# The narrow period of a feed-forward stage: first of eleven instead of last

## The chip, the cores and the metric

The kernel runs on all 8 cores of one Trainium2 chip, each on half of one of the four sequences (4096 rows and a halo). No core waits for another. The metric is the device time in microseconds of the slowest core; the engines are TensorE (PE), VectorE (DVE), ScalarE (ACT), GpSimd (POOL) and SyncE (SP), and PEld is the loading of weights into TensorE, which overlaps its matmuls.

## The reference

```python
x = x + _layernorm(_L0_attn_ref(_layernorm(x), gate_W, value_W, gamma, beta))
x = x + _layernorm(_L0_ffn_ref(_layernorm(x), w1, conv_w, conv_b, w2))

def _L0_attn_ref(x, gate_W, value_W, gamma, beta):   # x is (4, 8192, 1024)
    v = x @ value_W.T
    stacked = [v] + [roll(v, -s) for s in (-32, -16, -4, -1, 1, 4, 16, 32)]
    gates = sigmoid(x @ gate_W.T)                     # 9 gates of 1024
    out = sum(stacked * gates)
    return layernorm(out) * gamma + beta

def _L0_ffn_ref(x, w1, conv_w, conv_b, w2):           # hidden width 4096
    h = bit_linear(x, w1)              # row-wise 8-bit input, ternary weights
    h = depthwise_conv1d(h, conv_w, conv_b)           # 3 taps along the rows
    h = silu(h)
    return bit_linear(h, w2)           # h quantised by its row's maximum
```

## The kernel before

Each core works through one list of ticks. The first NS ticks are the gated part: one value or gate matmul group of 128 rows each. From tick F0 = NS on the ticks belong to the feed-forward stage; below, tick f is counted from F0. Each engine has its own loop over the ticks, in which an instruction stands at a fixed tick by tables written out by hand (MTR_AT, SBC_AT, HMX_AT, DIAG_AT, QI_AT, AND_AT, Y_AT). An engine works strictly in that order, and semaphores join the engines. The order is therefore by ticks; the times follow from the waits.

The feed-forward goes over the core's 4096 rows in 11 periods, PER, ten of 384 rows and one of 256. A period p has 32 ticks, one for each chunk hc of 128 of the 4096 hidden columns. PT0 holds the first row of each period, NTT its number of row tiles of 128 (3 or 2). In tick f = 32p + hc:

- TensorE does a W1 block, 8 matmuls (L1298) whose width is the period's rows and 2 for the convolution, 386 or 258 columns, into one PSUM bank of W1_BANK. Seven banks serve up to tick 41, five up to tick 56, three from then on. A bank is free once VectorE's second tap of its last user is done.
- ScalarE makes the first tap of the convolution (L1082, out of PSUM into `cv`), VectorE the second (L813) and third (L834); a tick later ScalarE applies SiLU (L1102) and writes the chunk into the ring of 80 chunks hsa, hsb, hsc.
- VectorE keeps each row's maximum of |h|: once in four ticks an AND over four chunks (L916, L920) and a MAX (L927), then a fold (L933, L938) at ticks 36 and 37 of the period.
- TensorE transposes the maximum (L1310, MTR_AT), VectorE reduces it (L943), GpSimd inverts it, VectorE puts the scales on diagonals (L953), and TensorE spreads them over the partitions (L1317, SBC_AT).
- VectorE then quantises the hidden rows in pieces of 8 chunks by 128 rows: a product (L968) in one tick, a cast (L961) in the next (QI_AT).

The second matrix follows LAG = 49 ticks behind: in tick f the W2 block does the 2 x NTT[p] matmuls of 512 columns (L1342) that belong to tick f - 49. A row tile y takes 64 matmuls; then come its statistics (L722, L723, L742), its scale (GpSimd), its way out of PSUM (ScalarE, L1200), and the closing add of the residual (VectorE, L989). For ticks 0 to 48 there is no W2 block, and for the last 49 ticks, 352 to 400, no W1 block.

Eleven tiles of the gated part still run their layer norms inside the feed-forward, one each 20 ticks from tick 55 on (LATE): VectorE's L863, L871, L879, L886 and L896 among the taps. SyncE loads each period's rows, transposed, into k3w[p % 2], and at tick 37 the second weights m2_t (L551), once the SiLU of tick 33 is done.

Of the kernel before, what the change touches and what calls it, by code (L numbers as in the profile page):

```python
# [161 lines left out]


F0 = NS
PER = [384] * 10 + [256]
NP = len(PER)
PT0 = [384 * p for p in range(NP)]
NTT = [n // 128 for n in PER]
LAG = 49
W1T = HC * NP  # L170
# [48 lines left out]
def build_program():  # L219
# [215 lines left out]
    with nc.Block() as block:  # L435
        @block.sync
        def _(E):
# [28 lines left out]
            for tick in range(5, F0 + FT + TAIL):  # L466
# [86 lines left out]
                for p in range(NP):  # L553
                    if tick == (F0 - 12 if p == 0 else F0 + HC * (p - 1) + 2):
                        nr = PER[p] + 16
                        q = max(CHAIN_OF[HALO], CHAIN_OF[min((PT0[p] + nr - 2) // 128, NT - 1)])
                        E.wait_ge(s_kst[0], 16 * (q // 2 + 1))
# [9 lines left out]
                        else:  # L567
                            E.wait_ge(s_w1, HC * (p - 1))
                        E.dma_start_transpose(out=k3w[p % 2][:, :, 0:nr], in_=k3_d[PT0[p]:PT0[p] + nr, :]).then_inc(s_k3w[p % 2], 16)

# [142 lines left out]
        def _(E):  # L713
# [57 lines left out]
            for tick in range(F0 + FT + TAIL):  # L771
# [38 lines left out]
                if 0 <= f < W1T:  # L810
                    hc, n = f % HC, PER[f // HC]
                    E.wait_ge(s_tap, f + 1)
# [17 lines left out]
                if 1 <= f <= W1T:  # L830
                    i = f - 1
                    hc, n = i % HC, PER[i // HC]
                    E.wait_ge(s_st1, i + 1)
# [69 lines left out]
                if f in AND_AT:  # L903
                    p, b = AND_AT[f]
                    n = PER[p]
                    E.wait_ge(s_silu, HC * p + 4 * b + 4)
# [489 lines left out]
```

## Time and profile before

| | |
|---|---|
| median of 3 runs | 2081.6 us (2076.13, 2081.6, 2194.04) |
| the profiled execution's own time | 2075.24 us |
| its span, slowest core | 2073.4 us (cores: 2070.3 to 2073.4) |
| mean granted clock of TensorE | 0.998 to 0.999 |
| TensorE busy | 2026.9 us, 98% |
| VectorE busy | 1519.6 us, 73% |
| ScalarE busy | 1157.7 us, 56% |
| GpSimd busy | 487.3 us, 24% |

The profile is of one execution, on its slowest core; the run of 2194.04 us is one in which cores of a die were granted a lower clock, which the profiled one was not. The share of an engine over the whole span is a mean over two very different parts: the feed-forward begins at about 1150 us, and VectorE works far more densely there than before it.

### The profile page before, as it was taken

Reading aid. Unit: us, or ns where it says so; the run is one execution under the profiler, and the core shown is the slowest. Engines: PE = TensorE matmul, PEld = TensorE weight load, DVE = VectorE, ACT = ScalarE, POOL = GpSimd, SP = SyncE. Lnnn points to the kernel's source line nnn. Section 1 sums busy time; section 2 is a strip of 40 time slices with the busy share of each in tenths; the row PEclk is TensorE's granted clock in tenths of the full one; section 3 lists DMA queues with packets and bytes.
Section 4 is the critical chain, followed back from the end, with each engine's and each line's share of the span. In section 5 each row is a group of like instructions: output and inputs, shape, how many; then the busy total and the mean of one; then the engine's idle time right before and its main releaser. Section 6 shows DMA issues by size and latency. Waiting matters only on the chain.

```text
span 2073.4 us, 35142 instructions; the slowest of 8 cores (2070.3 to 2073.4 us)
## 1 busy us (share of the span) xinstructions
PE 2026.9 (98%) x10374; PEld 998.5 (48%) x10482; DVE 1519.6 (73%) x2280; ACT 1157.7 (56%) x1614; POOL 487.3 (24%) x846
## 2 busy tenths in 40 slices
PE   6999999999999999999999999999999999999998
PEld 2444444444444444444444555545555555555563
DVE  4256565556778652677765889989999899898885
ACT  2322223466666557988875655555555555554441
POOL 2000000133443112432320003332333333321012
PEclk9999999999999999999999999999999999999999
DMA  9878899999989689889987242233123221211112
GB/s 228 222 189 227 232 235 230 265 325 304 315 296 312 201 210 319 281 279 309 301 275 224 78 118 58 70 90 84 56 93 96 73 83 40 80 57 42 42 42 92
DMA packets 167284, 366.56 MB, mean 177 GB/s; under 512 B 69462, under 2 KB 77990, under 8 KB 161720
## 3 DMA queue, kind: packets, MB, share of 16 engines
q1 hardware_dynamic: 132920, 258.11, 41.8%
q10 hardware_dynamic: 32304, 85.24, 11.0%
q0 software_dynamic: 1872, 20.97, 6.6%
q8 instruction: 85, 1.39, 0.3%
q14 instruction: 103, 0.84, 0.1%
HBM read 282.87 MB, written 88.11 MB: 179 GB/s over the span
## 4 chain that ended last, share of the span: by engine, by line
PE 90%; DVE 4%; issue 3%; POOL 1%; ACT 1%; DMA 1%; DVEq 0%; SPq 0%; ACTq 0%; POOLq 0%
PE ps L1281 48%; PE ps L1342 18%; PE ps L1298 18%; PE ps L1267 5%; DVE cv L834 1%; DMA acc<-x_tm 1%; PE ps L1238 1%; ACT cv L1082 1%; PE ps L1277 0%; DVE cv L813 0%; DVE hsb L968 0%; PE ps L1317 0%; PE ps L1222 0%; DVE yt L989 0%; DVE mt L927 0%
## 5 line engine op out<-in xcount | busy, mean ns | idle before, releaser
L1281 PE MATMUL ps<-gate_t,x1T 128*128 128x512 bf16 x4513 | 991.0, 379 | 5.3 <-issue 0.5
L1281 PEld LDWEIGHTS ps<-gate_t,x1T 128*128 128x128 bf16 x4608 | 450.2, 98 | 543.4 <-issue 1.8
L1298 PE MATMUL ps<-k3w,m_t 128*128 128x386 bf16 (+1 forms) x2816 | 497.2, 322 | 9.0 <-DVE cv L834 8.9
L1054 ACT ACTIVATE gr<-ps 128x1024 bf16<-128x1024 f32 x288 | 292.8, 1019 | 366.6 <-PE ps L1281 351.0
L808 DVE TENSOR_TENSOR pr<-gr,vr 128x1024 bf16<-128x1024 bf16 x256 | 176.9, 691 | 305.2 <-ACT gr L1054 250.3
L1082 ACT ACTIVATE cv<-ps,cw_s 128x384 f32<-128x384 f32 (+1 forms) x352 | 200.3, 569 | 341.1 <-PE ps L1298 340.8
L1298 PEld LDWEIGHTS ps<-k3w,m_t 128*128 128x128 fp8e4 x2816 | 273.9, 98 | 221.0 <-issue 25.5
L828 DVE TENSOR_TENSOR acc<-acc,pr 128x1024 f32<-128x1024 f32 x224 | 273.0, 1219 | 0.0
L813 DVE SCALAR_TENSOR_TENSOR cv<-ps,cw_s,cv 128x384 f32<-128x384 f32 (+1 forms) x352 | 211.5, 601 | 68.7 <-ACT cv L1082 68.0
L1342 PE MATMUL ps<-m_t,hsa 128*128 128x512 fp8e4 x896 | 216.5, 380 | 2.2 <-DVE hsa L961 2.2
L834 DVE SCALAR_TENSOR_TENSOR cv<-ps,cw_s,cv 128x384 f32<-128x384 f32 (+1 forms) x352 | 211.3, 600 | 0.0
L1342 PE MATMUL ps<-m_t,hsb 128*128 128x512 fp8e4 x768 | 187.1, 379 | 0.0
L1342 PEld LDWEIGHTS ps<-m_t,hsa 128*128 128x128 bf16 x896 | 87.5, 98 | 93.4 <-issue 3.3
L1342 PEld LDWEIGHTS ps<-m_t,hsb 128*128 128x128 bf16 x768 | 75.0, 98 | 74.6
L1267 PE MATMUL ps<-gate_t,x1T 128*128 128x512 bf16 x468 | 104.8, 379 | 1.8 <-ACT x1T L1021 1.2
L1102 ACT ACTIVATE hsa<-cv,convb_s 128x384 bf16<-128x384 f32 (+1 forms) x160 | 93.6, 586 | 14.2 <-DVE cv L834 13.9
L1342 PE MATMUL ps<-m_t,hsc 128*128 128x512 fp8e4 x384 | 93.2, 379 | 0.0
L1102 ACT ACTIVATE hsb<-cv,convb_s 128x384 bf16<-128x384 f32 x128 | 77.8, 608 | 14.4 <-DVE cv L834 14.2
L1115 ACT ACTIVATE wf<-wf 128x1024 f32<-128x1024 f32 x64 | 67.1, 1049 | 24.9 <-DMA wf<-w_prep 24.9
L797 DVE TENSOR_TENSOR acc<-gr,accv 128x1024 f32<-128x1024 bf16 x26 | 31.8, 1225 | 66.9 <-ACT gr L1054 66.8
L598 POOL TENSOR_SCALAR c_t<-mv_v 128x1 f32<-128x1 f32 x33 | 12.4, 377 | 284.9 <-DVE mv_v L742 284.8
L1122 ACT ACTIVATE wf<-wf,exps_s,ws 128x1024 f32<-128x1024 f32 x64 | 78.7, 1230 | 1.1 <-DMA wf<-w_prep 1.1
(134 smaller groups left out, 1841.6 us busy)
## 6 DMA issues: line engine op xcount, KB each, us to landing
vr<-v_dram SPq DMA_DIRECT2D x262, 256.0 KB
wf<-w_prep SPq DMA_DIRECT2D x128, 512.0 KB, 9.9
gate_t<-gw_dram SPq DMA_DIRECT2D x18, 2048.0 KB, 12.0
gate_t<-gate_prep POOLq DMA_DIRECT2D x9, 2048.0 KB, 21.8
gw_dram<-gate_t ACTq DMA_DIRECT2D x9, 2048.0 KB, 20.8
xt<-x_tm SPq DMA_DIRECT2D x32, 512.0 KB, 7.1
x_dram<-acc ACTq DMA_DIRECT2D x32, 512.0 KB, 7.3
xt<-x_dram SPq DMA_DIRECT2D x32, 512.0 KB, 4.3
```

Of the source, the lines that this page charges most:

```text
L808: E.tensor_tensor(pr[0:P, n % 3, :], gr[0:P, g3, :], value[0:P, :], ALU.mult).then_inc(s_prod, 1)
L813: E.scalar_tensor_tensor(cv(f, n), ps[:, W1_BANK[f], 1:n + 1], cw[:, 3 * hc + 1:3 * hc + 2], cv(f, n), ALU.mult, ALU.add).then_inc(s_st1, 1)
L828: E.tensor_tensor(acc[0:P, q % NACC, :], acc[0:P, q % NACC, :], pr[0:P, m % 3, :], ALU.add).then_inc(s_add, 1)
L834: E.scalar_tensor_tensor(cv(i, n), ps[:, W1_BANK[i], 2:n + 2], cw[:, 3 * hc + 2:3 * hc + 3], cv(i, n), ALU.mult, ALU.add).then_inc(s_st2, 1)
L1054: E.activation(gr[:, GR_NUM[s] % 3, :], ps[:, u:u + 2, :], AF.Sigmoid).then_inc(s_ev, 1)
L1082: E.activation(cv(i, n), ps[:, W1_BANK[i], 0:n], AF.Copy, scale=cw[:, 3 * hc:3 * hc + 1]).then_inc(s_tap, 1)
L1102: E.activation(h_chunks(i, 1, n)[:, 0, :], cv(i, n), AF.Silu, bias=convb[:, hc:hc + 1]).then_inc(s_silu, 1)
L1122: E.activation(wf[:, c % NWF, :], wf[:, c % NWF, :], AF.Identity, bias=magic[:, 0:1], scale=ws[:, c // HC:c // HC + 1]).then_inc(s_wrnd, 1)
L1267: mm = E.matmul(ps[:, u + h, :], x1T[:, x1_slot(k), kc, :], gate_t[:, unit % 2, kc, 512 * h:512 * h + 512], start=(kc == 0), stop=(kc == D ...
L1281: mm = E.matmul(ps[:, u + h, :], x1T[:, t % 12, kc, :], gate_t[:, unit % 2, kc, 512 * h:512 * h + 512], start=(kc == 0), stop=(kc == DC - 1))
L1298: mm = E.matmul(ps[:, W1_BANK[f], 0:w], m1_t[:, hc, 128 * kc:128 * kc + 128], k3w[p % 2][:, kc, 0:w], start=(kc == 0), stop=(kc == DC - 1))
L1342: mm = E.matmul(ps[:, u + h, :], h_chunks(HC * p + c, 1, 384)[:, 0, 128 * tt:128 * tt + 128], m2_t[:, c, 512 * h:512 * h + 512], start=(c ...
```

## The change

The period of 256 rows is put first; the ten of 384 rows follow. The first row of each period is summed up from the lengths.

```diff
 F0 = NS
-PER = [384] * 10 + [256]
+PER = [256] + [384] * 10
 NP = len(PER)
-PT0 = [384 * p for p in range(NP)]
+PT0 = [sum(PER[:p]) for p in range(NP)]
 NTT = [n // 128 for n in PER]
```

No instruction is added or taken away on any engine; widths and, through NTT and QI_AT, places change. TensorE at the start of the feed-forward, before (k3w_118 holds the rows of even periods, k3w_119 of odd ones; m_t are the weights, a "ps<-m_t,hsa" is a W2 block):

```order
L1281 MATMUL ps<-gate_t,x1T 128x512 x1584
L1298 MATMUL ps<-k3w_118,m_t 128x386 x256
L1298 MATMUL ps<-k3w_119,m_t 128x386 x88
L1310 MATMUL ps<-identb_s,mfin 128x128 x3
L1298 MATMUL ps<-k3w_119,m_t 128x386 x32
L1317 MATMUL ps<-diag,onesf_s 128x128 x3
L1298 MATMUL ps<-k3w_119,m_t 128x386 x24
L1342 MATMUL ps<-m_t,hsa 128x512 x6
L1298 MATMUL ps<-k3w_119,m_t 128x386 x8
```

The same place on TensorE after the change:

```order
L1281 MATMUL ps<-gate_t,x1T 128x512 x1584
L1298 MATMUL ps<-k3w_118,m_t 128x258 x256
L1298 MATMUL ps<-k3w_119,m_t 128x386 x88
L1310 MATMUL ps<-identb_s,mfin 128x128 x2
L1298 MATMUL ps<-k3w_119,m_t 128x386 x32
L1317 MATMUL ps<-diag,onesf_s 128x128 x2
L1298 MATMUL ps<-k3w_119,m_t 128x386 x24
L1342 MATMUL ps<-m_t,hsa 128x512 x4
L1298 MATMUL ps<-k3w_119,m_t 128x386 x8
```

The first 256 W1 matmuls are narrow, and W2 blocks have four matmuls for 32 ticks; the count of ticks between is the same. TensorE's end of the program, as a difference (- before, + after):

```order
 L1342 MATMUL ps<-m_t,hsb 128x512 x12
 L1342 MATMUL ps<-m_t,hsc 128x512 x32
 L1342 MATMUL ps<-m_t,hsb 128x512 x10
-L1310 MATMUL ps<-identb_s,mfin 128x128 x2
+L1310 MATMUL ps<-identb_s,mfin 128x128 x3
 L1342 MATMUL ps<-m_t,hsb 128x512 x22
 L1342 MATMUL ps<-m_t,hsc 128x512 x2
-L1317 MATMUL ps<-diag,onesf_s 128x128 x2
+L1317 MATMUL ps<-diag,onesf_s 128x128 x3
 L1342 MATMUL ps<-m_t,hsc 128x512 x30
-L1342 MATMUL ps<-m_t,hsa 128x512 x128
+L1342 MATMUL ps<-m_t,hsa 128x512 x192
```

The W2 matmuls behind the last W1 block grow by 64, one row tile. VectorE in ticks 60 to 62, before (cv are the taps, L871 a layer-norm step of a late tile):

```order
L927 TENSOR_TENSOR mt<-mt,abt 128x1536
L961 CAST hsa<-hsa 128x8x128
L722 BN_STATS st_50<-ps 128x6
L723 BN_STATS st_50<-ps 128x6
L813 SCALAR_TENSOR_TENSOR cv_121<-ps,cw_s,cv_121 128x384
L834 SCALAR_TENSOR_TENSOR cv_121<-ps,cw_s,cv_121 128x384
L871 SCALAR_TENSOR_TENSOR acc,c_sub<-acc,c_ra,beta_s 128x1024
L742 BN_AGGR mv_y<-st_50 128x2
L813 SCALAR_TENSOR_TENSOR cv_121<-ps,cw_s,cv_121 128x384
L834 SCALAR_TENSOR_TENSOR cv_121<-ps,cw_s,cv_121 128x384
L968 TENSOR_TENSOR hsa<-hsa,hscale 128x8x128
```

VectorE in the same ticks after the change:

```order
L927 TENSOR_TENSOR mt<-mt,abt 128x1536
L813 SCALAR_TENSOR_TENSOR cv_121<-ps,cw_s,cv_121 128x384
L834 SCALAR_TENSOR_TENSOR cv_121<-ps,cw_s,cv_121 128x384
L871 SCALAR_TENSOR_TENSOR acc,c_sub<-acc,c_ra,beta_s 128x1024
L813 SCALAR_TENSOR_TENSOR cv_121<-ps,cw_s,cv_121 128x384
L834 SCALAR_TENSOR_TENSOR cv_121<-ps,cw_s,cv_121 128x384
L968 TENSOR_TENSOR hsa<-hsa,hscale 128x8x128
```

The taps and the late tile's step stay at their ticks; the cast goes, since period 0 has a piece each four ticks instead of three in eight, and the first row tile's statistics move from tick 60 to tick 65.

## Rows read from the trace of the kernel before

**Rows 1.** The page, busy time, share of the span and instructions of each engine.
```profile
PE 2026.9 (98%) x10374; PEld 998.5 (48%) x10482; DVE 1519.6 (73%) x2280; ACT 1157.7 (56%) x1614; POOL 487.3 (24%) x846
```

**Rows 2.** Stretches: head, first W2 period, last period: busy us, clock, DMA.
```profile
1150.00:1222.00 72.00, 67.27 (x413) 40.11 (x412) 67.46 (x126) 54.34 (x100) 2.32 (x7) 1.00 0.36 97
1222.00:1306.00 84.00, 83.68 (x446) 43.92 (x445) 76.73 (x128) 43.89 (x77) 23.38 (x34) 0.98 0.16 41
...
1944.00:2014.00 70.00, 70.00 (x457) 44.47 (x456) 61.51 (x121) 31.68 (x68) 8.80 (x19) 1.00 0.14 46
```

**Rows 3.** Instructions in order of time, TensorE, head: start us, us, what, idle before.
```profile
1150.45 56.35 PE L1298 MATMUL ps<-k3w,m_t 128*128 128x386 bf16 x344
...
1212.30 2.77 PE L1298 MATMUL ps<-k3w,m_t 128*128 128x386 bf16 x16 [1.94 <-DVE cv L834]
```

**Rows 4.** The same view, TensorE, from the first W2 matmul.
```profile
1221.83 2.24 PE L1342 MATMUL ps<-m_t,hsa 128*128 128x512 fp8e4 x6 [2.17 <-DVE hsa L961]
1223.86 2.42 PE L1298 MATMUL ps<-k3w,m_t 128*128 128x386 bf16 x8
1226.12 1.46 PE L1342 MATMUL ps<-m_t,hsa 128*128 128x512 fp8e4 x6
```

**Rows 5.** The same view, TensorE, where the narrow period begins.
```profile
1941.58 1.47 PE L1298 MATMUL ps<-k3w,m_t 128*128 128x386 bf16 x8
1942.89 1.46 PE L1342 MATMUL ps<-m_t,hsa 128*128 128x512 fp8e4 x6
1944.18 1.04 PE L1298 MATMUL ps<-k3w,m_t 128*128 128x258 bf16 x8
1945.06 1.46 PE L1342 MATMUL ps<-m_t,hsa 128*128 128x512 fp8e4 x6
```

**Rows 6.** The same view, VectorE, in the head.
```profile
1174.70 0.55 DVE L920 TENSOR_SCALAR abt<-hsa 128x1536 uint16<-128x1536 uint16 x1
1175.17 0.62 DVE L813 SCALAR_TENSOR_TENSOR cv<-ps,cw_s,cv 128x384 f32<-128x384 f32 x1
1175.69 0.61 DVE L834 SCALAR_TENSOR_TENSOR cv<-ps,cw_s,cv 128x384 f32<-128x384 f32 x1
1176.22 0.95 DVE L927 TENSOR_TENSOR mt<-mt,abt 128x1536 bf16<-128x1536 bf16 x1
1177.08 0.62 DVE L813 SCALAR_TENSOR_TENSOR cv<-ps,cw_s,cv 128x384 f32<-128x384 f32 x1
```

**Rows 7.** The same view, VectorE, in the narrow period.
```profile
1997.61 0.42 DVE L920 TENSOR_SCALAR abt<-hsa 128x1024 uint16<-128x1024 uint16 x1
1997.94 1.22 DVE L968 TENSOR_TENSOR hsb<-hsb,hscale 128x1024 int16<-128x1024 bf16 x1
1999.08 0.48 DVE L813 SCALAR_TENSOR_TENSOR cv<-ps,cw_s,cv 128x256 f32<-128x256 f32 x1
1999.47 0.48 DVE L834 SCALAR_TENSOR_TENSOR cv<-ps,cw_s,cv 128x256 f32<-128x256 f32 x1
1999.86 0.69 DVE L927 TENSOR_TENSOR mt<-mt,abt 128x1024 bf16<-128x1024 bf16 x1
2000.46 0.42 DVE L961 CAST hsb<-hsb 128x1024 bf16<-128x1024 int16 x1
2000.79 1.23 DVE L989 TENSOR_TENSOR yt<-yt,xt 128x1024 f32<-128x1024 f32 x1
```

**Rows 8.** The waits of the whole span: us in total, times, longest us.
```profile
DVE cv L813 <- ACT cv L1082: 68.0, 96, 4.0
...
PE ps L1298 <- DVE cv L834: 8.9, 15, 1.9
```

**Rows 9.** Groups by line, VectorE, 1225 to 1860 us: busy us, mean ns.
```profile
L722 DVE BATCH_NORM_STATS2 st<-ps 128x6 f32<-128x512 f32 x22 | 15.3, 696 | 0.0
```

**Rows 10.** Second weights m2_t: SyncE's issue in time; size and us to landing.
```profile
1202.22 0.34 SPq L551 DMA_DIRECT2D m_t<-m_dram  x1
...
m_t<-m_dram SPq DMA_DIRECT2D x1, 4096.0 KB, 16.7
```

## The prediction

> **What bounds the kernel now.** I first read the busy table and the stretches: TensorE is busy 2026.9 of 2073.4 us [rows 1], so the sum of its work is the floor, and the change leaves that sum as it is. Every matmul of the eleven periods is still issued, with the same widths. What can change is only the time in which TensorE stands still. So the reader has to ask where it stands still now, and which engine makes it.
>
> In the stretches the answer is the head of the feed-forward, ticks 0 to 48, where there are W1 blocks and no W2 blocks. There TensorE is busy 67.27 of 72 us, thus idle 4.73, and VectorE is busy 67.46 [rows 2]. In the next 84 us, with W2 blocks beside, TensorE is idle 0.32 us, VectorE busy 76.73. Over the last narrow period TensorE is busy 70.00 of 70 us and VectorE only 61.51. So VectorE is the second bound, close behind: it sets the pace in the head, has some 9% to spare in full periods, and 12% in the narrow one at the end.
>
> The instructions in order of time give the head's length: the first W1 matmul starts at 1150.45 [rows 3], the first W2 matmul at 1221.83 [rows 4], 71.4 us. Two of its idle times have rows: 1.94 us for a PSUM bank that VectorE's second tap gives back [rows 3], 2.17 us for the first quantised piece of the hidden row [rows 4]. VectorE's sum over all of the feed-forward has 68.0 us of waits for ScalarE's first tap, which is its real spare time; TensorE's waits for VectorE's second tap are 8.9 us in all [rows 8].
>
> **Costs of the blocks.** From start to start, a W1 block of eight 386-column matmuls takes 1.31 us, a W2 block of six matmuls 1.29 us, and a W1 block of eight 258-column matmuls 0.88 us [rows 5]. On VectorE a tap of 384 rows costs 0.525 us (two taps 1.05), the AND of four chunks 0.47, the MAX 0.86 [rows 6]; with 256 rows 0.39 to 0.40, 0.33 and 0.60 [rows 7]. AND and MAX come once in four ticks, so a tick of the head asks of VectorE 1.05 + 1.33/4 = 1.38 us when wide and 0.79 + 0.93/4 = 1.02 us when narrow. TensorE asks 1.31 and 0.88. VectorE is the slower of the two in both, but by 0.07 us a tick when wide and by 0.14 when narrow.
>
> **Head, moved.** Thirty-two ticks there become narrow. TensorE's work in it falls by 32 x (1.31 - 0.88) = 13.7 us, which comes back in the last period at full price, since there it stands without a gap [rows 2]. The head shrinks by what VectorE saves: 64 taps x 0.13 = 8.3 us, eight ANDs x 0.14 = 1.1, seven MAXes x 0.26 = 1.8, and the fold, the reduction and the diagonals of a tile less, estimated from the same ratio at 0.7: 11.9 us. Beside this VectorE has about 1.5 us of short waits for ScalarE near the head's start; I take a third of that as saved, since ScalarE's ops become shorter too. So the head shrinks by 12.4 us and TensorE's work by 13.7: **+1.3 us**. The bounds: +2.5 with neither the waits nor the 0.7 saved; -4.7 if all idle time of the old head went. The steps from the fold to the first W2 matmul lie in ticks 37 to 49, which stay wide, so their idle times (1.94 and 2.17) stay in my sum. I take +1.3, nearest to VectorE's own count.
>
> **Loads moved with it.** The load of the second weights is issued at 1202.22 after the SiLU of tick 33 and lands after 16.7 us [rows 10], at 1218.9, before the first W2 matmul at 1221.83. Both ends of this race sit in the wide ticks, so it keeps some 2 us of its 2.9; if that cover went, each us late is a us. SyncE's other loads for the first periods wait on events of the same ticks and have tens of us. ScalarE is busy 54.34 of 72 us in the head [rows 2] and all its ops shrink there. All this costs nothing.
>
> **First W2 period, ticks 49 to 80.** It now has two row tiles: W2 blocks of four matmuls, 0.87 us instead of 1.29. A tick falls to 1.31 + 0.87 = 2.17 us (2.60 before), and the 13.9 us return in the last period. TensorE asks 32 x 2.17 + 0.8 for the transposes and the broadcast = 70.2 us. VectorE's W1 work is now the wide one of period 1, so only what belongs to row tiles shrinks. Its 76.73 us in an 84 us window [rows 2] are some 31.4 ticks, so 78.2 for 32. Off go three quantising products at 1.14 and four casts at 0.33 [rows 7] (4.7 us), and one row tile's statistics, two at 0.70 [rows 9], with its closing add, as long as a product (2.5 us together): 71.0 us. Before, VectorE had 78 of 84 us; now it has 71.0 for TensorE's 70.2. It becomes the bound by 0.8 us. It also loses elasticity: W1 blocks have three banks here, so TensorE may be three ticks ahead, and three ticks are 6.5 us now against 7.8. A tick with a layer-norm step of a late tile, a row tile's statistics and a cast then stops TensorE for part of a us. I take 0.8 plus some four stops of 0.3: **+2.0 us**. Low end 0 (the head's end leaves VectorE ahead), high end 8, if each of the seven products of 1.14 us stops TensorE once.
>
> **Later periods and end.** From tick 81 on every tick holds the same work as before up to tick 319. The lag with which VectorE enters costs a little: **+0.5 us** (0 to 1.5). In the last period W1 blocks are wide beside W2 blocks of six, as in the periods before it, where VectorE has 9% to spare; then come 49 ticks of W2 blocks alone, as before 17 of six and 32 of four. Twelve quantising pieces take 12 x 1.47 = 17.6 us from tick 365, and TensorE eats one in 2.7 ticks of 1.29 us, 3.5 us. So it doesn't wait: 0. The close behind the last matmul is unchanged.
>
> **Clock.** The W2 block after the 2.17 us idle time took 2.03 us to the next start instead of 1.29, and the W1 block behind it 2.26 instead of 1.31 [rows 4], so TensorE ran half speed (1.2 GHz) for a moment: some 1.7 us. The slowest core has it already; 0 in my sum, -1.7 if it goes, +1.7 for each further one.
>
> Sum: 2075.24 us (the profiled execution: span 2073.4 and 1.8 around it) + 1.3 + 2.0 + 0.5 = 2079.0. That execution lies below the median of the runs shown, 2081.6, and 1 us below the lowest, so a measured time should come some us higher: 2081.
>
> **Rivals.** *The waits of the head go.* After the narrow ticks there are 17 wide ones with 1.05 us of VectorE work (plus little) for 1.31 of TensorE, so VectorE may have caught up by tick 42. Then the 1.94 and 2.17 us and the clock's 1.7 vanish: 2079.0 - 5.8 = 2073, and the first W2 period gets its low end: 2071. Against: VectorE enters them with a lag limited only by seven banks. 0.15.
>
> *VectorE stops TensorE in the first W2 period at each product*: 2079 + 6 = 2085, with the measured offset 2087. For it: the products lie two ticks ahead of their use, and these ticks are now 0.9 us shorter. 0.2.
>
> *The clock falls, slower by over 2%.* In the narrow ticks TensorE would stand still a little at each bank. If that held it at half speed, a narrow tick would take 2 x 0.88 = 1.76 us, above VectorE's 1.02, and a wide one 2.61: the head would take 32 x 1.76 + 17 x 2.61 = 101 us instead of 59, +42 us: 2121. It decides over 2% only if the half speed lasts for the whole head. A few stumbles give 2084 to 2090. Against: the idle time of 1.94 us at 1210 was followed by matmuls at full pace (16 in 2.77 us [rows 3]).
> The Trainium skill (TensorE: Matmul & The Clock Gate, "A second HAM failure mode: psum-queue depth-cycling") says that short idle times between groups that cycle through PSUM banks can make the clock go up and down. By that rule this rival would hold; the trace agrees only for the one stumble at 1221.83.
>
> *The change does nothing that shows*: VectorE's count in both stretches is covered, 2075 to 2079. 0.15.
>
> **Numbers.** Forecast 0.4, head's waits gone 0.15, stops at each product 0.2, clock stumbles 0.08 and whole head 0.02, nothing 0.15. The range is 2072 to 2093, from the second case to the stumbles with the run's offset. A measurement of this kernel tells about 2% from no change; over 2% faster (2034 or less) no case reaches, I leave 0.01; slower 0.03.
>
> **What would show it.** Head (first W1 to first W2 matmul) 59 us; VectorE busy nearly all of it; waits of TensorE for the second tap in narrow ticks; first W2 period 72 us with TensorE idle about 2; last matmul block of 49 ticks without idle time. I am wrong if TensorE's idle time in the head is under 2 or over 9 us, or if the granted clock shows more than one fall.

## The result, and the profile after

The changed kernel takes 2085.15 us in the median of 9 runs, the kernel before 2076.87 in the median of 9. Without the runs in which cores of a die were granted a lower clock, which every ratio here leaves out, the ratio is 1.0035 [1.0024, 1.0046]: **slower by 8.3 us**, 0.35%. The three runs shown ahead of the prediction had a median of 2081.6, which six further ones brought down to 2076.87. The forecast of 2081 was therefore one of no change, and the kernel became slower.

TensorE's busy time is the first thing to read in the new profile:

```profile
PE 2035.3 (98%) x10482; PEld 997.2 (48%) x10482; DVE 1519.0 (73%) x2280; ACT 1157.7 (56%) x1614; POOL 482.6 (23%) x846
```

VectorE's and ScalarE's sums are those of [rows 1] within 0.6 us. TensorE's count is 10482, the number of weight loads in both kernels; the trace of before has 108 matmul records fewer [rows 1], so the 8 us more in TensorE's busy time are partly records and cannot be read as work. The reader has to go by start times.

The spans of the cores, with the granted clock of each:

```profile
core 3: 2083.0 us, clock 0.998
core 4: 2077.7 us, clock 0.999
```

Core 3 is the slowest; core 4 is one in which the granted clock never fell before the last matmul, and in the trace of before its span was 2071.7. I compare core 4 with core 4. Its TensorE, with start, duration, operation, and in brackets the idle time before it and what ended that:

```profile
1149.63 1.04 PE L1298 MATMUL ps<-k3w,m_t 128*128 128x258 bf16 x8
...
1170.76 3.73 PE L1298 MATMUL ps<-k3w,m_t 128*128 128x258 bf16 x32 [0.34 <-DVE cv L834]
...
1198.49 2.77 PE L1298 MATMUL ps<-k3w,m_t 128*128 128x386 bf16 x16 [1.45 <-DVE cv L834]
...
1207.53 1.02 PE L1342 MATMUL ps<-m_t,hsa 128*128 128x512 fp8e4 x4 [1.91 <-DVE hsa L961]
1208.39 1.47 PE L1298 MATMUL ps<-k3w,m_t 128*128 128x386 bf16 x8
...
1279.36 1.47 PE L1298 MATMUL ps<-k3w,m_t 128*128 128x386 bf16 x8
...
1916.95 1.47 PE L1298 MATMUL ps<-k3w,m_t 128*128 128x386 bf16 x8
...
1998.44 1.47 PE L1298 MATMUL ps<-k3w,m_t 128*128 128x386 bf16 x8
...
2011.40 0.33 PE L1310 MATMUL ps<-identb_s,mfin 128*128 128x128 bf16 x3
...
2018.13 0.91 PE L1317 MATMUL ps<-diag,onesf_s 128*128 128x128 f32 x6 [1.22 <-DVE diag L953]
2018.88 6.64 PE L1342 MATMUL ps<-m_t,hsc 128*128 128x512 fp8e4 x30
2025.35 13.98 PE L1342 MATMUL ps<-m_t,hsa 128*128 128x512 fp8e4 x64
...
2041.61 27.79 PE L1342 MATMUL ps<-m_t,hsa 128*128 128x512 fp8e4 x128 [2.28 <-ACT yt L1200]
```

The same view of core 4 in the kernel before, at the same steps:

```profile
1150.46 1.80 PE L1298 MATMUL ps<-k3w,m_t 128*128 128x386 bf16 x10
...
1221.86 1.45 PE L1342 MATMUL ps<-m_t,hsa 128*128 128x512 fp8e4 x6 [2.18 <-DVE hsa L961]
1223.15 1.47 PE L1298 MATMUL ps<-k3w,m_t 128*128 128x386 bf16 x8
...
1305.12 1.47 PE L1298 MATMUL ps<-k3w,m_t 128*128 128x386 bf16 x8
...
2028.66 0.61 PE L1317 MATMUL ps<-diag,onesf_s 128*128 128x128 f32 x4
...
2035.58 27.79 PE L1342 MATMUL ps<-m_t,hsa 128*128 128x512 fp8e4 x128
```

Before, TensorE has no idle time behind 1305; after, two idle times stand in the last period, 1.22 and 2.28 us. Differences of such starts give the length of each stage. "End" is from tick 351, the last with a W1 block, to the end of the last W2 block; "own work" is what the moved matmuls alone would change, a tick's W1 block at 1.31 or 0.88 us and its W2 block at 1.29 or 0.86, and, in the head and the end, the transposes and broadcasts of one row tile less or more (some 0.35 us).

| stage (core 4) | before | after | change | own work | left over | forecast of it |
|---|---|---|---|---|---|---|
| first W1 to first W2 matmul | 71.40 | 57.91 | -13.49 | -14.0 | +0.5 | +1.3 |
| first W2 block and ticks 50 to 80 | 1.29 + 81.97 | 0.86 + 70.96 | -11.44 | -13.8 | +2.4 | +2.0 |
| ticks 81 to 319 | 637.45 | 637.60 | +0.15 | 0 | +0.15 | +0.5 |
| ticks 320 to 350 | 68.26 | 81.49 | +13.23 | +13.2 | 0 | 0 |
| end | 52.54 | 70.95 | +18.41 | +14.6 | **+3.8** | **0** |
| close behind the last matmul | 8.36 | 8.31 | -0.05 | 0 | -0.05 | 0 |

The left-over column sums to 6.8 us, inside the measured interval (5.0 to 9.6 us). The two idle times are 3.5 of the end's 3.8. The slowest cores differ by 9.6 us in the two traces, and the other 2.8 come from ahead of the first changed instruction: the first W1 matmul of core 3 came at 1153.37 in after's trace, against 1150.45 in [rows 3], with no changed instruction ahead of it. Over all traces of this study that start lies anywhere from 1147.4 to 1157.6, by core and run.

**Why TensorE waits in the end.** VectorE of core 4 in the kernel after, in order of time:

```profile
2014.27 0.55 DVE L943 TENSOR_REDUCE hmx<-ps 128x3 f32<-128x384 bf16 x1
...
2026.09 1.22 DVE L968 TENSOR_TENSOR hsa<-hsa,hscale 128x1024 int16<-128x1024 bf16 x1
...
2027.75 1.22 DVE L968 TENSOR_TENSOR hsa<-hsa,hscale 128x1024 int16<-128x1024 bf16 x1
...
2029.41 1.22 DVE L968 TENSOR_TENSOR hsa<-hsa,hscale 128x1024 int16<-128x1024 bf16 x1
2030.55 0.69 DVE L722 BATCH_NORM_STATS2 st<-ps 128x6 f32<-128x512 f32 x1
...
2033.21 0.20 DVE L742 BATCH_NORM_AGGREGATE mv_y<-st 128x2 f32<-128x12 f32 x1
```

Row tile 28 is complete in PSUM at 2025.35, when TensorE goes on to tile 29, and its two banks are those of tile 30. Its statistics (L722) start only 5.2 us later. The last period's twelve quantising pieces stand in twelve ticks in a row, and a piece costs VectorE 1.66 us from start to start (2026.09, 2027.75, 2029.41) where a tick of TensorE's costs 1.29. VectorE falls back by 0.37 us a tick, and whatever stands among the pieces falls back with it. That alone is not new: in the kernel before, the step that corresponds is that of tile 29, complete at 2035.58, and its statistics start 5.1 us later. TensorE's transposes there, and VectorE's reduction and statistics:

```profile
2023.37 0.28 PE L1310 MATMUL ps<-identb_s,mfin 128*128 128x128 bf16 x2
```
```profile
2024.74 0.41 DVE L943 TENSOR_REDUCE hmx<-ps 128x2 f32<-128x256 bf16 x1
...
2040.65 0.69 DVE L722 BATCH_NORM_STATS2 st<-ps 128x6 f32<-128x512 f32 x1
```

Behind the statistics comes GpSimd, whose five small ops make the tile's scale:

```profile
2033.58 1.43 POOL L706 TENSOR_SCALAR c_t<-mv_y,hR 128x1 f32<-128x1 f32 x1 [10.43 <-DVE mv_y L742]
...
2036.94 1.41 POOL L709 TENSOR_SCALAR c_ya<-c_t,c 128x1 f32<-128x1 f32 x1 [0.17 <-POOL c_t L708]
2038.34 1.66 POOL L710 TENSOR_SCALAR c_yb<-mv_y,c_t,c_cres 128x1 f32<-128x1 f32 x1
2046.43 0.27 POOL L706 TENSOR_SCALAR c_t<-mv_y,hR 128x1 f32<-128x1 f32 x1 [6.43 <-DVE mv_y L742]
...
2048.04 0.28 POOL L709 TENSOR_SCALAR c_ya<-c_t,c 128x1 f32<-128x1 f32 x1 [0.17 <-POOL c_t L708]
2048.30 0.33 POOL L710 TENSOR_SCALAR c_yb<-mv_y,c_t,c_cres 128x1 f32<-128x1 f32 x1
```

While VectorE quantises, the five take from 2033.58 to 2040.00, 6.4 us; a tile later, with the pieces over, the same five take 2.2 us. Then ScalarE empties the banks (L1200 at 2040.15, 1.20 us long), and TensorE starts tile 30 at 2041.61. In the kernel before, the last period had two row tiles and eight pieces; GpSimd in the corresponding step on core 4:

```profile
2043.69 1.43 POOL L706 TENSOR_SCALAR c_t<-mv_y,hR 128x1 f32<-128x1 f32 x1 [10.44 <-DVE mv_y L742]
...
2047.39 0.33 POOL L710 TENSOR_SCALAR c_yb<-mv_y,c_t,c_cres 128x1 f32<-128x1 f32 x1
```

These five took 4.0 us, since the last product was over (2046.7) when the last two of them began. From the complete tile to the start of L1200 it was thus 12.3 us before and 14.8 after: 2.5 us more, of which GpSimd's five ops beside the four further pieces are 2.4, and the statistics 0.1. L1200 ended at 2049.09 before, and the next tile's first matmul started half of the 27.79 us block behind 2035.58, 0.3 us later. After the change TensorE starts 0.26 us behind the end of L1200 (2041.35 to 2041.61), so the kernel before had almost nothing to spare, and nearly all of the 2.5 us became a wait. This split is read from the rows of two traces; no experiment sets it apart.

The 1.22 us belong to the diagonals. VectorE begins the reduction (L943) 2.9 us behind the transposes (2011.40), before 1.4, since it comes out of wide ticks; its diagonals (L953) are ready at 2017.99, and the broadcast starts at 2018.13. Before, they were ready at 2027.95 for a broadcast at 2028.66.

**The granted clock** has moved as well. Before, on 4 of 8 cores, the W2 block behind the idle time of 2.17 or 2.18 us ran at 1.2 GHz as in [rows 4]. After, that idle time is 1.91 us and no core shows the fall; but on cores 0 and 3, the two slowest, it falls behind the 2.28 us. On core 3 this stretch has, in order, length, busy time of TensorE, weight loads, VectorE, ScalarE and GpSimd, the granted clock, and the DMA share and rate:

```profile
2044.00:2054.00 10.00, 8.69 (x34) 3.62 (x35) 5.97 (x10) 2.27 (x2) 1.72 (x5) 0.83 0.33 107
```

At either place a core that falls loses 1.6 to 1.7 us.

### The profile page after: what moved, and what is told of

Read it like the earlier page. It is cut to its first block, busy times and chain, and to the rows that moved or that the text cites. A ratio compares the mean times of both kernels' runs of the same rounds, so it can differ in the third digit from the quotient of the medians.

```text
span 2083.0 us, 35250 instructions; the slowest of 8 cores (2076.4 to 2083.0 us)
## 1 busy us (share of the span) xinstructions
PE 2035.3 (98%) x10482; PEld 997.2 (48%) x10482; DVE 1519.0 (73%) x2280; ACT 1157.7 (56%) x1614; POOL 482.6 (23%) x846
## 4 chain that ended last, share of the span: by engine, by line
PE 79%; DVE 6%; issue 5%; DMA 4%; ACT 2%; POOL 2%; SPq 1%; DVEq 0%; ACTq 0%; POOLq 0%
PE ps L1281 43%; PE ps L1342 15%; PE ps L1298 15%; PE ps L1267 5%; DMA wf<-w_prep 2%; DVE cv L834 2%; SPq L494 1%; DMA vr<-v_dram 1%; DMA acc<-x_tm 1%; DVE cv L813 1%; ACT cv L1082 1%; DVE mt L927 1%; PE ps L1238 1%; DVE hsb L968 0%; DVE yt L989 0%
## 5 line engine op out<-in xcount | busy, mean ns | idle before, releaser
L813 DVE SCALAR_TENSOR_TENSOR cv<-ps,cw_s,cv 128x384 f32<-128x384 f32 (+1 forms) x352 | 209.3, 595 | 67.1 <-ACT cv L1082 66.3
L834 DVE SCALAR_TENSOR_TENSOR cv<-ps,cw_s,cv 128x384 f32<-128x384 f32 (+1 forms) x352 | 209.0, 594 | 0.0
L1102 ACT ACTIVATE hsb<-cv,convb_s 128x384 bf16<-128x384 f32 x128 | 77.8, 608 | 12.6 <-DVE cv L834 12.3
L797 DVE TENSOR_TENSOR acc<-gr,accv 128x1024 f32<-128x1024 bf16 x26 | 31.8, 1225 | 63.9 <-ACT gr L1054 63.9
```

What stands on the lines that cost most here:

```text
L813: E.scalar_tensor_tensor(cv(f, n), ps[:, W1_BANK[f], 1:n + 1], cw[:, 3 * hc + 1:3 * hc + 2], cv(f, n), ALU.mult, ALU.add).then_inc(s_st1, 1)
L834: E.scalar_tensor_tensor(cv(i, n), ps[:, W1_BANK[i], 2:n + 2], cw[:, 3 * hc + 2:3 * hc + 3], cv(i, n), ALU.mult, ALU.add).then_inc(s_st2, 1)
L1102: E.activation(h_chunks(i, 1, n)[:, 0, :], cv(i, n), AF.Silu, bias=convb[:, hc:hc + 1]).then_inc(s_silu, 1)
```

## The experiments

Twelve kernels, in four groups, each group beside the kernel before on one chip. Ratios are against before in that group.

**1. Where must the narrow period stand?** Theory 1: the wide period at the end is what costs, wherever the narrow one goes. Rival: the narrow first period costs, in the head and the first W2 period.

```diff
-PER = [384] * 10 + [256]
+PER = [384] * 8 + [256] + [384] * 2
```

> The narrow period is the ninth of eleven: the last period has three row tiles as in the changed kernel, but the head and the first W2 period stay wide as before, and the narrow period's own W2 blocks (ticks 305 to 336) come after the last layer norm of a late tile. Theory 1 (the end costs: twelve quantising pieces and a wide W1 block ahead of the last 49 ticks make TensorE wait 1.22 us for the diagonals and 2.28 us for the row tile three from the last to leave PSUM): TensorE waits some 3.5 to 4 us in the last 49 ticks as in the changed kernel, the time is 4 us above before, 2081. Rival (the narrow head and the first W2 period cost nearly all, the end's waits come from a lag that VectorE brings along from there): the end has no wait, the time is 2077 to 2078.

Measured: 2086.25 against 2075.38, 1.0049 [1.0033, 1.0065]. The head and first W2 period are before's (71.39 and 81.97 us), and the end is after's (70.99). TensorE of core 4 has after's idle times:

```profile
2022.44 0.91 PE L1317 MATMUL ps<-diag,onesf_s 128*128 128x128 f32 x6 [1.25 <-DVE diag L953]
...
2045.92 27.79 PE L1342 MATMUL ps<-m_t,hsa 128*128 128x512 fp8e4 x128 [2.28 <-ACT yt L1200]
```

Theory 1 holds for the end, but its time, 2081, was missed by 5 us. The head's work is before's, so this order keeps both places for a clock fall (4 cores in the head, 3 in the end). And this order has a cost of its own that neither theory named: ticks 248 to 279 take 4.4 us more than before's less the 24 narrow W1 blocks in them (80.44 instead of 86.26 - 10.2 = 76.0 us). From 1750 to 1850 us TensorE of core 4 waits for the second tap (us in total, times, longest):

```profile
PE ps L1298 <- DVE cv L834: 5.1, 5, 1.4
```

So a narrow period cost time at both of the places tried ahead of the last. That the pieces of a wide period and a late tile then meet shorter ticks is the likely reason; it was not tested.

**2. Spread the last pieces.** If tile 28's statistics are late because pieces stand ahead of them, a piece in every second tick takes the 2.28 us away.

```diff
-... + (8 * i // NTT[p] if p < NP - 1 else i): (p, i) ...
+... + (8 * i // NTT[p] if p < NP - 1 else 2 * i): (p, i) ...
```

> The changed kernel with the twelve quantising pieces of the last period in each second tick (365, 367, ... 387) instead of each tick. Theory 1 (the statistics of the row tile that ends in tick 368 stand behind five quantising products on VectorE): its statistics start some 2 us earlier, TensorE's wait of 2.28 us for ScalarE's way out of PSUM shrinks to 0 to 0.3 us, no clock fall there on any core, the wait of 1.22 us for the diagonals stays: some 2082 to 2083 against 2085. Rival (GpSimd's five operations, 6.4 us here, are the cause, not the place of the statistics): the wait stays over 1.5 us and the time at 2085.

Measured: 2078.88 against 2075.38, 1.0016 [1.0005, 1.0027]; the end 68.52 instead of 70.95. TensorE of core 4:

```profile
2017.37 0.91 PE L1317 MATMUL ps<-diag,onesf_s 128*128 128x128 f32 x6 [1.23 <-DVE diag L953]
2018.12 6.64 PE L1342 MATMUL ps<-m_t,hsc 128*128 128x512 fp8e4 x30
2024.59 41.60 PE L1342 MATMUL ps<-m_t,hsa 128*128 128x512 fp8e4 x192
```

All 192 matmuls of the last three tiles run in one block. No core has a clock fall. The other wait, 1.23 us, is untouched: it is another mechanism. The statistics now start 2.1 us behind the complete tile instead of 5.2, and GpSimd's five ops take 5.2 us instead of 6.4, so L1200 starts 9.4 us behind it instead of 14.8. The rival, GpSimd alone, is refuted as it was put: its ops are still 3 us above their 2.2 and the wait is gone. But the edit moves both links, and it doesn't say which of them the change had made longer; the rows above do.

**3. Late layer norms out of the first W2 period.** There VectorE also carries two late tiles. They move behind it:

```diff
-    CSTART[_q] = NS + 55 + 20 * (_q - LATE)
+    CSTART[_q] = NS + 85 + 18 * (_q - LATE)
```

> The changed kernel with the layer norms of the eleven late tiles from tick 85 on, one each 18 ticks, instead of from tick 55 on, one each 20. Theory 2 (the first W2 period costs 2.4 us because VectorE has 71 us of work for TensorE's 70.2, of it some 6.5 us of late tiles): ticks 50 to 81 take 69 to 69.5 us instead of 70.96, and ticks 81 to 320 up to 1 us more since the same steps stand closer: 2084 in all. Rival (what costs there is the shorter room of three ticks for each quantising product): ticks 50 to 81 still take over 70.5 us, and 81 to 320 more than before: 2086.

Measured: 2078.26 against 2075.38, 1.0013 [1.0000, 1.0026]. The first W2 period took 68.24 us instead of 70.96, and ticks 81 to 319 took 0.85 less, where up to 1 more was expected. In the stretch before, after (both core 4), and here (core 0):

```profile
1223.00:1305.00 82.00, 81.68 (x445) 43.30 (x444) 76.41 (x128) 43.91 (x76) 22.16 (x34) 1.00 0.16 46
```
```profile
1209.00:1279.00 70.00, 68.43 (x378) 36.12 (x376) 66.25 (x113) 41.61 (x74) 16.70 (x29) 1.00 0.15 47
```
```profile
1208.00:1276.00 68.00, 68.00 (x381) 37.03 (x381) 62.10 (x108) 35.41 (x65) 5.36 (x11) 1.00 0.14 36
```

TensorE's idle time of 1.57 us in after is gone, and VectorE has room again. That the late tiles' work was what stopped TensorE here is shown, with its size: 2.7 us gone, against 0.5 for the same edit on the kernel before (experiment 7), so 2.2 of the 2.4. The edit takes load off ScalarE and GpSimd too; that VectorE was the engine is read from TensorE's waits, which are all for its instructions.

**4. Is the spreading a gain by itself?** The same edit as in 2, on the kernel before.

> The kernel before with the eight quantising pieces of the last period in each second tick. It is the control for the same edit on the changed kernel. In the kernel before TensorE has no wait in the last 49 ticks, so both theories expect no change: 2077, within 1 us. If the spread itself made the pieces late for the last row tile, it would be slower by 1 to 3 us.

Measured: 2075.91 against 2075.38, 0.9997 [0.9986, 1.0009]; the end stays 52.54. With eight pieces there is nothing to mend.

**5. Both edits, 2 and 3.**

> The changed kernel with both edits that were tried alone: the last period's quantising pieces in each second tick, and the late tiles from tick 85 on, one each 18. If the costs lie in separate stretches, they add: ticks 50 to 81 at 68.2 us, 81 to 320 at 636.7, 351 to the last matmul at 68.5, together 6.0 us below the changed kernel and 1.3 us above before on cores without a clock fall in either: 2076 to 2077. Rival (VectorE only carries its backlog on, so that what is saved early comes back late): one of the three stretches is over 1 us longer than when edited alone.

Measured: 2080.78 against 2080.9, 1.0007 [0.9996, 1.0018]. Stages 57.91, 68.24, 636.75, 81.49, 68.53: the gains add up. With both edits the changed order is 0.9 us longer by these stages than the kernel before, which the timed runs can't tell from zero.

**6. Take the broadcast's wait away, first way.** Broadcast, copy and pieces of the last period two or more ticks later, beside both edits (before this, SBC_AT and SCP_AT had 44 for it and QI_AT 45):

```diff
-SBC_AT = {HC * p + (46 if p == 0 else 44): p for p in range(NP)}
+SBC_AT = {HC * p + (46 if p in (0, NP - 1) else 44): p for p in range(NP)}
-SCP_AT = {HC * p + (45 if p == 0 else 44): p for p in range(NP)}
+SCP_AT = {HC * p + (46 if p == NP - 1 else 45 if p == 0 else 44): p for p in range(NP)}
-QI_AT = {HC * p + (46 if p == 0 else 45) + ...
+QI_AT = {HC * p + (47 if p == NP - 1 else 46 if p == 0 else 45) + ...
```

> As the kernel with both edits, and the last period's diagonals are spread over the partitions two ticks later (366 instead of 364), with its first quantising piece at tick 367. TensorE's wait of 1.22 us for the diagonals goes, since two W2 blocks of 1.29 us lie in between, and the first piece is still a tick ahead of its use: ticks 351 to the last matmul take 67.3 us instead of 68.5, the time is 1.2 us lower, 2075. Rival: the pieces become late instead, and the wait moves to the first W2 block of the last period: no gain.

Measured: 2081.2 against 2080.9, 1.0001 [0.9990, 1.0012]; the end 68.98, no better than 68.53. On core 3 TensorE now waits for the first piece:

```profile
2022.38 41.60 PE L1342 MATMUL ps<-m_t,hsa 128*128 128x512 fp8e4 x192 [1.77 <-DVE hsa L961]
```

The rival was right: the wait had only moved.

**7. Edit 3 on the kernel before.**

> The kernel before with the late tiles from tick 85 on, one each 18 ticks. It tells whether that edit mends what the change broke or would help either kernel. In the kernel before ticks 50 to 81 hold 0.3 to 0.5 us of waits, so at most 0.5 us can go there; ticks 81 to 320 should gain the same 0.85 us as in the changed kernel: 1 to 1.3 us below before, 2074.

Measured: 2081.59 against 2080.9, 1.0006 [0.9994, 1.0017]. The first W2 period gains 0.48 us, but ticks 264 to 279 take 45.0 to 48.0 us instead of 43.4, by core: one period's rows are loaded from a late tile's output, which this edit brings later.

**8. Broadcast and copy one tick later, pieces where they were**, beside both edits.

```diff
+SBC_AT = {HC * p + (46 if p == 0 else 45 if p == NP - 1 else 44): p for p in range(NP)}
+SCP_AT = {HC * p + (45 if p in (0, NP - 1) else 44): p for p in range(NP)}
```

> The changed kernel with both edits (pieces in each second tick, late tiles from tick 85 on), and the spreading of the last period's diagonals one tick later (365) with the first piece left at tick 365. When it was moved two ticks and the first piece with it, the wait of 1.23 us went but one of 1.77 us came for the first piece, since its product then stood behind the closing add of a row tile at tick 366, which itself waits for ScalarE. If that is the reason, the first piece now stands ahead of that add, both waits are gone, and ticks 351 to the last matmul take 67.3 us instead of 68.5. If the scales are simply ready too late, a wait of about 1 us comes back at either place.

Measured: 2074.82 against 2076.29, 0.9995 [0.9985, 1.0004]; the end 68.30. TensorE of core 1 still waits 0.91 us. Its cause is in VectorE and ScalarE, in that order here:

```profile
2019.05 1.23 DVE L968 TENSOR_TENSOR hsa<-hsa,hscale 128x1024 int16<-128x1024 bf16 x1 [3.58 <-ACT hscale L1109]
```
```profile
2017.29 1.21 ACT L1200 ACTIVATE yt<-ps,c_yb,c_ya 128x1024 f32<-128x1024 f32 x1 [15.65 <-POOL c_yb L710]
2018.39 0.48 ACT L1109 ACTIVATE hscale<-ps 128x384 f32<-128x384 f32 x1
```

A tick later, the copy of the scales stands behind L1200 of the same tick, which waits for GpSimd.

**9. Late tiles closer together**, 16 ticks apart instead of 18, beside the edits of 8.

> As the kernel before it, with the late tiles from tick 85 on one each 16 ticks, so that each period of 32 ticks holds two of them at the same places. Theory: TensorE's idle time between ticks 81 and 320 (8 to 9 us above its work) comes from ticks in which a late tile's step falls together with VectorE's other extras; adding up VectorE's row times tick by tick, places 21 and 5 of a period collide with the fewest. Ticks 81 to 320 take 633.5 to 635 us instead of 636.7, the time is 2072 to 2074, below the kernel before. Rival (it is the mean load of VectorE, which stands closer now, 16 against 18 ticks): 81 to 320 grow by 1 us or more.

Measured: a ratio of 1.0003 [0.9991, 1.0014]; the plain median, 2091.2, is no measure of it. My expectation fell: ticks 81 to 319 took 637.97 us, more than the 636.76 of 8, with 43.58 us in each of four stretches of 16 ticks (from 120, 152, 184 and 216) for which 8 took 41.6 to 42.5. The rival, mean load, had forecast such a growth as well. The waits stand at one place of each period, where VectorE has two steps of a late tile (L896, L863) beside a MAX, a cast and a closing add; that speaks for the places, but no run sets the two apart:

```profile
1387.77 1.47 PE L1298 MATMUL ps<-k3w,m_t 128*128 128x386 bf16 x8 [1.29 <-DVE cv L834]
```

**10. The same on the kernel before.**

> The kernel before, narrow period last, with the late tiles from tick 85 on, one each 16 ticks. If the late tiles' places are worth 3 us in either order, this gains 0.5 us in ticks 50 to 81 and 3 us in 81 to 320 and is at 2071 to 2073, 1 to 2 us below or level with the best narrow-first kernel. It tells whether the narrow period's place still matters once the clumps are gone: the difference between the two should be the head's 0.4 us less the clock fall that half of the cores have in the wide head.

Measured: 2076.73 against 2076.29, 1.0001 [0.9990, 1.0012]; 637.80 us there. No gain.

**11. The broadcast alone a tick later**, the copy and the pieces as in after, beside both edits.

```diff
+SBC_AT = {HC * p + (46 if p == 0 else 45 if p == NP - 1 else 44): p for p in range(NP)}
```

> As the kernel with TensorE's spreading of the last period's diagonals at tick 365, but ScalarE's copy of the scales stays at tick 364. In the former the copy stood behind ScalarE's way out of a row tile (tick 364), which waits for GpSimd, and VectorE's first product waited 3.58 us for it: that took back 0.9 of the 1.23 us. If this order on ScalarE is the reason, both waits are gone now: ticks 351 to the last matmul take 67.3 us instead of 68.3, and the time is 1 us lower than that kernel's, 2073 to 2074, 1 us below before. If the scales themselves are late, a wait of near 1 us stays at the first W2 block of the last period.

Measured: 2073.96 against 2075.57, 0.9992 [0.9983, 1.0002]; the end 67.23, as expected. TensorE of core 1 has no idle time left in it:

```profile
2014.19 5.34 PE L1342 MATMUL ps<-m_t,hsc 128*128 128x512 fp8e4 x24
2019.38 41.60 PE L1342 MATMUL ps<-m_t,hsa 128*128 128x512 fp8e4 x192
```

With all three waits gone (2.28 and 1.22 us in the end, and those of the first W2 period) the changed order is level with the kernel before; the interval doesn't exclude 1.

**12. Late tiles from tick 75 on**, on the kernel before, to test the reason given in 7.

```diff
-    CSTART[_q] = NS + 55 + 20 * (_q - LATE)
+    CSTART[_q] = NS + 75 + 18 * (_q - LATE)
```

> The kernel before with the late tiles from tick 75 on, one each 18 ticks. From tick 85 on it had extra waits of 1.6 to 4.5 us between ticks 264 and 280: with the narrow period last each period ends 128 rows further on, so the rows of the period loaded at tick 258 need a late tile that was stored at tick 268 only. From tick 75 on that tile is stored at 258. If this is the reason, ticks 264 to 280 take 44.2 us as in the narrow-first kernel, 81 to 320 take 636.6 to 637, and the kernel is 0.5 to 1.3 us below before, 2075. Rival: the late tiles' places suit only the narrow-first order, and 81 to 320 take 637.5 or more.

Measured: 2078.08 against 2075.57, 1.0011 [1.0002, 1.0020]. Ticks 264 to 279 are back at 43.42 us, so the reason holds; but other stretches now take more (136 to 151 44.54, 232 to 247 44.43), and ticks 81 to 319 sum to 640.17. On core 2, for one, VectorE's second tap waits 4.02 us for the first, which stands on ScalarE behind a late tile's step that waits for GpSimd, and TensorE then stands idle for 0.98 us:

```profile
1732.91 0.62 DVE L813 SCALAR_TENSOR_TENSOR cv<-ps,cw_s,cv 128x384 f32<-128x384 f32 x1 [4.02 <-ACT cv L1082]
```
```profile
1730.01 1.24 ACT L1173 ACTIVATE acc<-acc,c_bm,c_am 128x1024 f32<-128x1024 f32 x1 [2.34 <-POOL c_scm L678]
```

## Why the prediction was wrong

- **The step that failed is the last period and end**, "So it doesn't wait: 0." It measured +3.8 us. The step asked whether TensorE would run out of pieces, and it did not. It didn't ask what else hangs on the twelve pieces: the statistics of tile 28 stand behind them on VectorE (5.2 us late, but 5.1 in the kernel before too), and GpSimd's five ops run beside them (6.4 us instead of 4.0, with four pieces more), and these hold up ScalarE and the PSUM banks of tile 30 (2.28 us, taken away by 2). The wide last period also makes VectorE reach the reduction (L943) 2.9 us after the transposes instead of 1.4, which gives the 1.22 us (taken away by 11). The step also priced a piece at 1.47 us; with the time between them a piece took 1.66.
- **The offset was wrong by itself.** The working gave 2079.0 on an execution of 2075.24, thus +3.8 us. I then raised it to 2081 for the median of the three runs shown; nine runs gave 2076.87. Against that median the working said 2080.7, slower, where 2085.15 was measured. The stated range of 2072 to 2093 holds it. The rival *VectorE stops TensorE in the first W2 period at each product* had 2085 to 2087; that it lies nearest is luck, as its mechanism is refuted below.
- **Head: +1.3 forecast, +0.5 measured.** Its length is 57.9 us instead of the 59 named. VectorE set the pace, as said: TensorE stood idle at a bank four times before 1198, once for 0.18 and three times for some 0.34 us. The two later idle times fell to 1.45 and 1.91 us and did not go, so the rival *the waits of the head go* got 0.8 of their 4.1 us.
- **First W2 period: +2.0 forecast, +2.4 measured.** The waits in it are three for the second tap, 0.9 us, and one for a piece, 0.5 us; the rest is slower pace. The rival with a stop at each product is refuted by these counts.
- **Later periods: +0.5 forecast, +0.15 measured.** The load of the second weights made nothing wait: TensorE's idle time ahead of the first W2 matmul was for a quantised piece, and 0.27 us shorter than before.
- **Clock: 0 forecast.** The fall in the head went, which the prediction had priced at -1.7 but not taken, and one came in the end, which it had not: the place moved with the longest idle time. The rival in which narrow ticks hold the clock down is refuted: in the stretch with the four short idle times, core 4 has

```profile
1150.00:1198.00 48.00, 45.83 (x361) 34.40 (x358) 45.91 (x106) 39.21 (x85) 0.37 (x2) 1.00 0.36 99
```

  a granted clock of 1.00. The rule from the Trainium skill on which that rival drew (TensorE: Matmul & The Clock Gate, "A second HAM failure mode: psum-queue depth-cycling") is not borne out at idle times of this size. The one stumble that the prediction counted for it, at 1221.83, stood behind a wait for a quantised piece, not for a PSUM bank.

## What to carry to other kernels

When more work moves under a resource that looks free, ask for each engine not only whether its consumer starves but what stands behind the new work in its queue, and follow that to the buffers it frees; here the statistics behind the pieces, and GpSimd's ops beside them, held two PSUM banks. The end of a pipeline is a poor cover for added work, since nothing later absorbs it: the kernel before was less than 0.3 us from the same wait, and a margin of that size has to be read from the trace. Rate a small change against many runs of the base, not against three.

## What the runs showed of the hardware

**GpSimd's small ops depend on what VectorE does.** On core 4 after the change the same op (L709) takes 1.41 us beside quantising products and 0.28 without. It starts at 2036.94, and the product of that moment and the slow op end together:

```profile
2037.07 1.22 DVE L968 TENSOR_TENSOR hsa<-hsa,hscale 128x1024 int16<-128x1024 bf16 x1
```

This one ends at 2038.29, L709 at 2038.35; L706 (2033.58, 1.43) and L710 (2038.34, 1.66) likewise end within 0.1 us of a product. The Trainium skill (SBUF — State Buffer, "Who interferes with whom") states that a VectorE instruction with two SBUF inputs contends with a GpSimd instruction that reads SBUF. The product has two inputs there, and the trace agrees: five ops take 6.4 us instead of 2.2. The same section says that the order of issue decides which of the two is held up. By the recorded starts GpSimd's op begins 0.13 to 0.4 us ahead of the product and is still the one that takes longer, while the product keeps its 1.22 us; the traces don't bear out that part.

**Behind one idle time the clock fell on some cores and not on others.** Behind 2.17 or 2.18 us at the same place it fell on half of the cores (24 of 48, in before and in experiments 1, 4, 7, 10 and 12), behind 2.28 us in the end on 7 of 24 (after, and experiments 1 and 3), behind 1.9 to 2.0 us on none of the 64 cores of the eight kernels with the narrow period first, and never behind 1.22 us. Length alone doesn't decide it: at one place in experiment 7 idle times of 2.48, 2.61 and 3.33 us (cores 2, 0 and 1) were followed by no fall, and one of 3.12 us (core 7) by one.

**Most stages repeat to within 0.1 us between cores** where the clock doesn't fall and no load comes late, while the time at which the feed-forward begins differs by 10 us between cores and runs. A single profile therefore shows changes of a fraction of a us in a stage that nine timed runs can't.
